# Layer 1 attention of a four-layer transformer kernel: the rotary partner by a VectorE shuffle in place of a second projection

## The diff under test

The second projection of q and k in layer 1 is no longer made. VectorE reads the one accumulator twice, times the signed sin (into `rot_sin`, which lies where `gate_in` of the MLP lies) and times cos, waits for both, gives the bank back, and shuffles the sin product between neighbouring partitions into `rot[:, which, 1, :]`. GpSimd then subtracts in place of adding, since the sign of the swapped sin row is the other one. The swapped weights are still loaded and split, but no matmul reads them.

```diff
@@ fills_in
     if kind == "attn" and s in ("q", "k", "v"):
-        return 2 if layer == 1 and s != "v" else 1
+        return 1
@@ counts_of
     if layer == 1:
-        c.update(rot_a=4, rot_b=4, k32=2)
+        c.update(rot_a=4, rot_s=4, rot_b=4, k32=2)
@@ build
         rot = place("rot", [P, 2, 2, BLK], F32, rot_at)
+        rot_sin = gate_in[:, :]
@@ tensor engine, stages q and k
                     up_rows(ph, s, k, b, 0, (0 if s == "q" else width) + k * P)
-                    if layer == 1:
-                        up_rows(ph, s, k, b, 1, (768 if s == "q" else 1024) + k * P)
@@ vector engine, stages q and k of layer 1
-                    for u, (bias, tab, cnt) in enumerate(((f"{s}1", "cos", "rot_a"), (f"{s}s1", "sin", "rot_b"))):
-                        bank, at = a_slot(ph, s, k, b, u)
-                        dve.wait_ge(sem[f"a_full{bank}"], at + 1)
-                        nc.vector.scalar_tensor_tensor(by_seq(rot[:, which, u, :]), by_seq(acc_a[bank]), col(bias, k),
+                    bank, at = a_slot(ph, s, k, b)
+                    dve.wait_ge(sem[f"a_full{bank}"], at + 1)
+                    dve.wait_ge(sem["rot_b"], n_at("rot_b", ph, b, nth - 1))
+                    for dst, tab, cnt in ((rot_sin, "sin", "rot_s"), (rot[:, which, 0, :], "cos", "rot_a")):
+                        nc.vector.scalar_tensor_tensor(by_seq(dst), by_seq(acc_a[bank]), col(f"{s}1", k),
                                                        col(tab, 0, S).unsqueeze(1).to_broadcast([P, SEQ, S]),
                                                        ALU.add, ALU.mult).then_inc(sem[cnt], 1)
-                        dve.wait_ge(sem[cnt], n_at(cnt, ph, b, nth))
-                        dve.sem_inc(sem[f"a_free{bank}"], 1)
+                    dve.wait_ge(sem["rot_s"], n_at("rot_s", ph, b, nth))
+                    wait_alone(dve, sem["rot_a"], n_at("rot_a", ph, b, nth))
+                    dve.sem_inc(sem[f"a_free{bank}"], 1)
+                    nc.vector.stream_shuffle(rot[:, which, 1, :], rot_sin, [p ^ 1 for p in range(32)]).then_inc(sem["rot_b"], 1)
@@ gpsimd, stages q and k of layer 1 (k likewise)
-                        nc.gpsimd.tensor_tensor(rot[:, 0, 0, :], rot[:, 0, 0, :], rot[:, 0, 1, :], ALU.add).then_inc(sem["q32"], 1)
+                        nc.gpsimd.tensor_tensor(rot[:, 0, 0, :], rot[:, 0, 0, :], rot[:, 0, 1, :], ALU.subtract).then_inc(sem["q32"], 1)
```

More of the change, by code:

```diff
@@ L1239, in stage_of @@
                     if s == "q":
-                        nc.gpsimd.tensor_tensor(rot[:, 0, 0, :], rot[:, 0, 0, :], rot[:, 0, 1, :], ALU.add).then_inc(sem["q32"], 1)
+                        nc.gpsimd.tensor_tensor(rot[:, 0, 0, :], rot[:, 0, 0, :], rot[:, 0, 1, :], ALU.subtract).then_inc(sem["q32"], 1)
                     else:
-                        nc.gpsimd.tensor_tensor(rot[:, 1, 0, :], rot[:, 1, 0, :], rot[:, 1, 1, :], ALU.add).then_inc(sem["k32"], 1)
+                        nc.gpsimd.tensor_tensor(rot[:, 1, 0, :], rot[:, 1, 0, :], rot[:, 1, 1, :], ALU.subtract).then_inc(sem["k32"], 1)
                 elif s == "divide":
```

## The program it belongs to

```python
def _rope(x):
    T, hd = (x.shape[1], x.shape[-1])
    inv_freq = 1.0 / 10000.0 ** (jnp.arange(0, hd, 2, dtype=jnp.float32) / hd)
    ang = jnp.arange(T, dtype=jnp.float32)[:, None] * inv_freq[None, :]
    cos = jnp.cos(ang)[None, :, None, :]
    sin = jnp.sin(ang)[None, :, None, :]
    x0, x1 = (x[..., 0::2], x[..., 1::2])
    o0 = x0 * cos - x1 * sin
    o1 = x1 * cos + x0 * sin
    return jnp.stack([o0, o1], axis=-1).reshape(x.shape)

def _mha(x, w_qkv, b_qkv, w_ao, b_ao, n_head):
    B, T, C = x.shape
    hd = C // n_head
    qkv = x @ w_qkv + b_qkv
    q, k, v = jnp.split(qkv, 3, axis=-1)
    q = _rope(q.reshape(B, T, n_head, hd)).transpose(0, 2, 1, 3)
    k = _rope(k.reshape(B, T, n_head, hd)).transpose(0, 2, 1, 3)
    v = v.reshape(B, T, n_head, hd).transpose(0, 2, 1, 3)
    attn = jnp.einsum('bhqd,bhkd->bhqk', q, k) * (1.0 / np.sqrt(hd))
    attn = jax.nn.softmax(attn, axis=-1)
    out = jnp.einsum('bhqk,bhkd->bhqd', attn, v)
    ...
    return out @ w_ao + b_ao
```

## Baseline

| what | value |
|---|---|
| median of 3 runs (range) | 2225.43 us (2223.94 to 4509.24) |
| the profiled execution: time / span | 2222.83 us / 2221.0 us |
| mean granted clock of TensorE in it | 0.993 of full |
| PE busy over the span | 2087.0 us (94%) |
| DVE / ACT / POOL busy | 1344.9 (61%) / 997.9 (45%) / 407.9 us (18%) |
| layer 1 attention: first and last rotation product | 411.2 and 706.0 us |
| in 516 to 552 us: PE / DVE / ACT / POOL busy of 36.00 us | 34.03 / 25.85 / 15.30 / 10.56 us |
| in 552 to 588 us: PE / DVE / ACT / POOL busy of 36.00 us | 33.90 / 25.60 / 17.46 / 9.68 us |
| chain that ended last, by engine | PE 76%, DVE 10%, issue 8%, ACT 3%, POOL 2% |

### One profiled run, no edit

One profiled execution on the slowest core, in us unless ns is written; L12 is line 12 of the kernel. 1 busy time (PEld: TensorE's weight loads), 2 busy tenths in 40 slices (PEclk: granted clock), 3 DMA queues, 4 the chain that ended last, 5 costly groups with the idle time before them and its releaser, 6 DMA issues.

```text
span 2221.0 us, 45198 instructions
## 1 busy us (share of the span) xinstructions
PE 2087.0 (94%) x15856; PEld 1692.9 (76%) x15856; DVE 1344.9 (61%) x2570; ACT 997.9 (45%) x1608; POOL 407.9 (18%) x425
## 2 busy tenths in 40 slices
PE   5889999999999999999999999998899999999998
PEld 4777788777777778787777777776688787787887
DVE  4564665667767565654555544546766677775664
ACT  2443455545444333334444444444344555554443
POOL 1121211223222010110112111112511222220000
PEclk9999999999999999999999999999999999999999
DMA  5000000000000000000000000000000000000000
GB/s 213 10 14 9 8 11 7 15 8 14 7 14 10 10 19 9 19 10 11 7 6 5 0 5 5 5 1 13 5 7 5 10 10 10 5 5 1 28 19 29
DMA packets 17855, 33.30 MB, mean 15 GB/s; under 512 B 1266, under 2 KB 11762, under 8 KB 17138
## 3 DMA queue, kind: packets, MB, share of 16 engines
q1 hardware_dynamic: 17778, 32.25, 4.5%
HBM read 28.06 MB, written 4.19 MB: 15 GB/s over the span
## 4 chain that ended last, share of the span: by engine, by line
PE 76%; DVE 10%; issue 8%; ACT 3%; POOL 2%; DVEq 0%; DMA 0%; ACTq 0%; SPq 0%; POOLq 0%
PE psum L541 20%; PE psum L543 19%; PE psum L542 19%; PE psum L632 4%; PE psum L645 3%; PE psum L578 2%; PE psum L665 2%; PE psum L731 2%; PE psum L679 1%; PE psum L621 1%; DVE xn L1010 1%; DVE h_lo L1030 1%; PE psum L498 1%; DVE hm L1020 1%; DVE hm L1025 1%
## 5 line engine op out<-in xcount | busy, mean ns | idle before, releaser
L541 PE MATMUL psum<-h_hi,w_lo 128*128 128x512 f32 x1152 | 479.7, 416 | 28.2 <-DVE h_lo L1030 21.6
L543 PE MATMUL psum<-h_hi,w_hi 128*128 128x512 f32 x1152 | 457.9, 398 | 0.0
L542 PE MATMUL psum<-h_lo,w_hi 128*128 128x512 f32 x1152 | 457.7, 397 | 0.0
L1141 DVE TENSOR_TENSOR hid_lo<-hid,hid_hi 128x512 fp32r<-128x512 f32 x256 | 201.7, 788 | 263.2 <-ACT hid_hi L896 262.9
L541 PEld LDWEIGHTS psum<-h_hi,w_lo 128*128 128x128 f32 x1152 | 218.8, 190 | 85.4 <-issue 25.8
L896 ACT ACTIVATE hid_hi<-hid 128x512 fp32r<-128x512 f32 x256 | 161.9, 632 | 225.7 <-PE psum L543 134.7
L543 PEld LDWEIGHTS psum<-h_hi,w_hi 128*128 128x128 f32 x1152 | 218.1, 189 | 53.8
L542 PEld LDWEIGHTS psum<-h_lo,w_hi 128*128 128x128 f32 x1152 | 218.7, 190 | 42.1
L1082 DVE TENSOR_REDUCE mx<-psum 128x8 f32<-128x512 f32 x192 | 132.4, 690 | 160.6 <-PE psum L621 107.3
L891 ACT ACTIVATE hid<-psum,vec 128x512 f32<-128x512 f32 x192 | 131.9, 687 | 199.9 <-PE psum L543 197.9
L541 PE MATMUL psum<-hid_hi,w_lo 128*128 128x512 f32 x512 | 202.8, 396 | 5.8 <-DVE hid_lo L1141 3.9
(11 more groups left out here) (118 smaller groups left out, 3717.3 us busy)
## 6 DMA issues: line engine op xcount, KB each, us to landing
stage<-in_w_dram SPq DMA_DIRECT2D x24, 256.0 KB, 2.7
stage<-in_w_dram SPq DMA_DIRECT2D x8, 512.0 KB, 3.5
out_dram<-xres SPq DMA_DIRECT2D x8, 512.0 KB, 2.9
xres<-in_x_dram SPq DMA_DIRECT2D x1, 3584.0 KB, 18.9
modw_mod<-in_modw_dram SPq DMA_DIRECT2D x2, 1536.0 KB, 13.8
stage<-in_w_dram SPq DMA_DIRECT2D x8, 384.0 KB, 3.3
stage<-in_w_dram SPq DMA_DIRECT2D x8, 192.0 KB, 2.4
modw_film<-in_modw_dram SPq DMA_DIRECT2D x1, 1024.0 KB, 6.9
```

The lines of the kernel that those rows point to most:

```text
L541: nc.tensor.matmul(dst, s_lo, m_hi, start=start and j == 0, stop=False)
L542: nc.tensor.matmul(dst, s_hi, m_lo, start=False, stop=False)
L543: ins = nc.tensor.matmul(dst, s_hi, m_hi, start=False, stop=stop and j == len(pairs) - 1)
L1141: nc.vector.tensor_tensor(hid_lo[:, slot, :], hid32[:, slot, :], hid_hi[:, slot, :].bitcast(F32), ALU.subtract).then_inc(sem["hid"], 1)
```

## Measured

Run time went up by 0.74%.

The kernel became slower: 2239.93 us (median of 4 runs, 2239.22 to 2243.47) against 2224.68 us before, a ratio of 1.0074 with a 95% interval of 1.0058 to 1.009. One of the four runs before took 4509.24 us, and the ratio leaves it out. The medians lie 15.3 us apart, where 15 us in the other direction were forecast and 2192 to 2224 us was the range.

What follows compares the result with a forecast made beforehand. Layer 1 attention was taken as TensorE-bound for most of a block. Savings of 2.8 less 0.8 and 0.5 left 1.5 us a block, 12 for eight, and a little more: 2210 us, 8 in 10 within 2192 to 2224.

Steps and rivals of the forecast that it cites:

- TensorE bounds most of the block, and the fills removed are 1.4 us each, 44.8 in all: Layer 1 attention: TensorE busy about 34 of 36 us; removed fills save 5.6 us a block, 44.8 if all on the path.
- The shuffle takes some 0.7 us with some 0.15 us of waiting: VectorE in layer 1's rotation: the added shuffle and waiting make 3.4 us a block on about 25.7.
- The chain behind a rotation does not get shorter, so the first q half brings nothing and the second k half costs 0.8 us: Layer 1 rotation: chain some 0.1 us later; first q half gives about 0, k copies and scores 4 come 0.8 us later.
- VectorE's lag takes back 0.5 us a block, so that 1.5 us a block are left: At the next scores, lag takes about 0.5 us from two halves giving 1.4 us each; 1.5 us a block remain.
- The strongest way to a slower kernel would be a shuffle of 2 us, at 2237 us: Shuffle of 512 columns on VectorE: both tight chains grow 1.3 us more, VectorE becomes the bound, 2237 us.

## Looking back

### Why the prediction was wrong

The change takes the second projection of q and k out of layer 1's attention, 44.8 us of matmul work, and has VectorE shuffle one product instead. The measured times are 2224.68 us before and 2239.93 after. The forecast was 2210 us.

**The main cause is the granted clock of TensorE, which fell behind the waits that the change made longer.** With the second projection gone TensorE idles in each block for the rotation, 3.14 and then 0.89 us at the end of one block and 2.06 us ahead of its fifth scores, and behind these waits it runs at 1.2 in place of 2.4 GHz: 0.50 granted from 584 to 586 us, 0.90 on the mean of the stage from 410 to 710 us against 0.99 before. (The granted clock is the share of full speed that the chip gave TensorE.) With matmuls that nothing reads put into those waits, and all else as after the change, the kernel took 2224.23 us and the stage's clock was 0.99 again. That is 15.7 us less than after the change, which had cost 15.3.

**The stage as a square.** Time between the first and the last rotation product, from one trace of each kernel:

| one fill for q and k each | waits left as they are | waits filled, clock 0.99 |
|---|---|---|
| with the shuffle | 312.0 us (the change) | 292.8 us |
| without the shuffle | 281.6 us | 273.4 us |

Before the change it was 294.8 us. Read from the lower right: taking the second projection away is worth 21.4 us (294.8 - 273.4); the shuffle takes back 19.4 (292.8 - 273.4); the clock takes 19.2 more (312.0 - 292.8). That makes 17.2 us longer. Without the shuffle the clock costs 8.2 us only (281.6 - 273.4), so a part of the shuffle's harm comes by way of the clock. These prices are good to some 3 us: by the median times the clock costs 15.7 us with the shuffle in, and the trace of the change is of the slowest of its four runs, that of the filled kernel of the fastest of its ten.

Step by step:

- *TensorE bounds most of the block, and the fills removed are 1.4 us each, 44.8 in all.* Right as to the work: each of the three lines of a projection made 1088 of these matmuls in place of 1152, 192 fewer in all, which is 44.8 us at 0.233 us each. TensorE's busy time over the whole execution fell only from 2087.0 to 2072.7 us, since in the slow stretches each matmul takes longer.
- *The shuffle takes some 0.7 us with some 0.15 us of waiting.* Nearly right: 0.73 us, and 0.24 us of idling ahead of it.
- *The chain behind a rotation does not get shorter, so the first q half brings nothing and the second k half costs 0.8 us.* The mechanism was right, and its size nearly so: two halves of 1.4 us, 2.8 us a block, were to be left before the shuffle's price, and without the shuffle and with the clock held it was 2.7 (21.4 / 8). The two halves that bring nothing show as waits: without the shuffle, and with the waits left as they are, TensorE waited 11.6 us for the k copies, 1.6 before, and 22.1 us at the ends of the blocks (16.9 for the exponential, 5.2 for q), 9.6 before. That is 10.0 and 12.5 us more, 1.3 and 1.6 us a block, or about one fill of 1.4 us each. With the shuffle the fifth scores waited 2.06 us for the k copies, where the forecast makes 2.2 (the fill of 1.4 that is gone and 0.8 of delay).
- *VectorE's lag takes back 0.5 us a block, so that 1.5 us a block are left.* Mis-sized. With the clock held the stage was 2.0 us shorter than before (294.8 - 292.8), in all eight blocks together, where 12 us and a little more were forecast. At a block's end the chain became 1.1 us longer where 0.1 was forecast: the first scores came 7.8 us after the q fill began, 6.7 before. The lag is one in a row: k's shuffle and the softmax behind it push q's products on VectorE from some 577.5 us (the fill's last matmul ends at 577.2, and a product follows 0.3 us behind) to 578.10; then comes q's own shuffle. By stage times the shuffle cost 2.4 us a block (19.4 / 8), and the sum had 1.4 us for the k delay, the lag and the 0.1 us of the chain together.
- *The clock.* It was in no term. The step that failed is that a wait of TensorE was priced at its own length. The forecast put halves at about 0 because TensorE waits there anyway, and so let the longer waits be free. But 14 of the 15 waits of 2 us or more had a stretch at 1.2 GHz behind them, which took 30.6 us of granted clock in the stage against 1.7 before.
- *The strongest way to a slower kernel would be a shuffle of 2 us, at 2237 us.* The time came within 3 us of that by luck: the shuffle took 0.73 us, and the reason was another.

**The long wait was not the place to mend.** The 3.14 us wait ended with an exponential on ScalarE that stood behind the four k copies. With the copies moved behind it that wait went away, the one for q grew from 8.3 to 32.7 us, and the time stayed, 2242.63 us. As far as this one move shows, what paces a block is the chain from the q fill over VectorE, GpSimd and ScalarE to the next block's first scores.

**What stays open.** The spare matmuls may overshoot a wait and so lengthen a block a little, so 292.8 and 273.4 us may lie above the stage with a full clock. Without the shuffle and with the waits filled the kernel took 2216.63 us, 7.2 us more than with the waits unfilled, since layer 2 lost some 13 us there for a cause that stays open; so the 273.4 us hold for the stage and not for the kernel. And the work that comes ahead of q's products on VectorE was not moved, so the share of k's shuffle against q's own in the 19.4 us is argued from one block's timeline.

### What to carry to other kernels

Taking work from the engine that bounds a stage pays only down to the next chain, and a chain of three other engines (here 7.8 us from fill to scores) does not shrink when TensorE does less. When TensorE is near full and its clock stands at 2.4 GHz, price a longer wait (here 2 us and more) at its length plus the stretch at 1.2 GHz that may follow it, and look at the granted clock in slices of 2 us around each wait. An experiment that fills the waits with matmuls nobody reads splits the two: here it gave back 15.7 us.

### What the runs showed of the hardware

- TensorE was busy for 82% of the stage (247.43 of 300 us), and yet the granted clock went to 0.50 in fourteen stretches over eight blocks, most of them behind single waits of 2.1 us and behind pairs of 3.1 and 0.9 us, such as the slices of 0.81, 0.50 and 0.84 from 582 to 588 us. Before the change, with waits of 1.6 us, it did so once in the stage. Without the shuffle the waits were 2.4 and 1.3 us a block from 470 us on, and all six slow stretches there stood behind waits of 2.4 us, none behind those of 1.3. A wait of 2.1 us does not always do it: with the k copies moved behind the exponential, the last four blocks had slow stretches behind their waits of 4.1 us alone, and none behind those of 2.1.
- The kernel without the shuffle, given 34 spare matmuls a block in layer 1 and nothing else, lost some 13 us in layer 2: VectorE's waits for the scores there went from 107.4 to 120.6 us, TensorE stood for 2.1 us in the midst of a group of matmuls with no releaser, and the DMA queue that the profile calls instruction moved 68 packets in place of 49. With the shuffle in and 44 spare matmuls a block it moved 50, and the waits stayed at 107.4 us. Compare stages, not only totals, when an experiment adds instructions.
